# One of four feed-forwards done on tokens sorted by expert, in tiles of 128 slots, instead of every expert on every token

**Profiler page.** One profiled execution on the slowest core, in us unless ns is written; L12 is line 12 of the kernel. 1 busy time (PEld: TensorE's weight loads), 2 busy tenths in 40 slices (PEclk: granted clock), 3 DMA queues, 4 the chain that ended last, 5 costly groups with the idle time before them and its releaser, 6 DMA issues.

```text
span 552.5 us, 6698 instructions
## 1 busy us (share of the span) xinstructions
PE 503.2 (91%) x2125; PEld 316.1 (57%) x2125; DVE 388.8 (70%) x810; ACT 281.2 (51%) x472; POOL 150.9 (27%) x154
## 2 busy tenths in 40 slices
PE   5789889989988979999899999999988999889996
PEld 2467755556446746665656677777733333345663
DVE  1878447999877668656458988888853654668875
ACT  4054525775814544561164455555465868755442
POOL 1498500577776000430000038404700000000000
PEclk9999999999959999999799999999988999999999
DMA  8422100000025000110000002201000000000000
GB/s 310 185 58 59 30 1 1 1 0 1 0 81 173 15 1 1 43 44 1 0 1 1 1 30 87 57 1 30 15 0 0 1 1 1 0 1 1 1 19 19
DMA packets 9827, 17.53 MB, mean 32 GB/s; under 512 B 1217, under 2 KB 8641, under 8 KB 9538
## 3 DMA queue, kind: packets, MB, share of 16 engines
q1 hardware_dynamic: 9794, 17.12, 9.5%
HBM read 16.59 MB, written 0.52 MB: 31 GB/s over the span
## 4 chain that ended last, share of the span: by engine, by line
PE 61%; DVE 17%; ACT 12%; issue 5%; POOL 4%; DMA 1%; DVEq 0%; SPq 0%; POOLq 0%; PEldq 0%; ACTq 0%
PE ps L660 11%; PE ps L664 10%; PE ps L661 10%; PE ps L591 3%; PE ps L511 3%; PE ps L726 3%; PE ps L516 3%; PE ps L900 2%; DVE arena L1586 2%; ACT arena L1233 1%; ACT arena L1234 1%; ACT arena L1235 1%; PE ps L949 1%; POOL arena L445 1%; PE ps L564 1%
## 5 line engine op out<-in xcount | busy, mean ns | idle before, releaser
L1130 ACT ACTIVATE hidh<-arena 128x512 fp32r<-128x512 f32 x82 | 51.8, 632 | 76.4 <-DVE arena L1586 74.2
L660 PE MATMUL ps<-xnh,wh 128*128 128x512 f32 x196 | 83.5, 426 | 3.9 <-DVE arena L1577 2.3
L664 PE MATMUL ps<-xnl,wh 128*128 128x512 f32 x196 | 77.6, 396 | 0.0
L661 PE MATMUL ps<-xnh,wl 128*128 128x512 f32 x196 | 77.1, 393 | 0.0
L432 POOL CAST wh<-stage 128x384 fp32r<-128x384 f32 x49 | 25.5, 521 | 176.1 <-PE ps L664 167.3
L1586 DVE TENSOR_TENSOR arena<-ps,arena 128x512 f32<-128x512 f32 x72 | 49.5, 687 | 22.0 <-PE ps L726 21.8
L1545 DVE TENSOR_TENSOR hidl<-arena,hidh 128x512 fp32r<-128x512 f32 x82 | 58.9, 718 | 7.0 <-ACT hidh L1130 2.2
L434 POOL TENSOR_TENSOR wl<-stage,wh 128x384 fp32r<-128x384 f32 x49 | 59.2, 1207 | 3.9
L660 PEld LDWEIGHTS ps<-xnh,wh 128*128 128x128 f32 x196 | 37.1, 189 | 19.1 <-issue 10.7
L660 PE MATMUL ps<-hidh,wh 128*128 128x512 f32 x98 | 43.8, 447 | 4.6 <-ACT hidh L1130 2.5
L1123 ACT ACTIVATE arena<-ps 128x512 f32<-128x512 f32 x64 | 38.1, 599 | 17.6 <-PE ps L664 16.7
(11 more groups left out here) (248 smaller groups left out, 895.4 us busy)
## 6 DMA issues: line engine op xcount, KB each, us to landing
stage<-in_units SPq DMA_DIRECT2D x56, 192.0 KB, 2.4
w_heads<-in_heads SPq DMA_DIRECT2D x1, 1676.0 KB, 8.6
w_heads<-in_dft SPq DMA_DIRECT2D x1, 1280.0 KB, 5.8
w_a<-in_a SPq DMA_DIRECT2D x1, 580.0 KB, 8.9
xT<-in_x SPq DMA_DIRECT2D x1, 512.0 KB, 3.6
out<-xT SPq DMA_DIRECT2D x2, 256.0 KB, 2.0
w_a<-in_a SPq DMA_DIRECT2D x1, 411.5 KB, 5.0
w_base<-in_base SPq DMA_DIRECT2D x1, 336.0 KB, 4.0
```

The costliest lines, as they stand in the source:

```text
L660: mm(o, unit_part(wh, u, n), hi, start=start, stop=False)
L661: mm(o, unit_part(wl, u, n), hi, start=False, stop=False)
L664: return mm(o, unit_part(wh, u, n), lo, start=False, stop=stop)
L1130: nc.scalar.activation(hidh[:, m % 3, :], hid[:, m % 3, :], ACT.Copy).then_inc(s["hh"], 1)
```

**Starting point.**

| | before |
|---|---|
| time, median of 3 runs (lowest to highest) | 558.61 us (556.02 to 559.96) |
| the profiled execution: its own time / span of its profile | 554.48 / 552.5 us |
| busy share of the span: TensorE (PE), VectorE (DVE), ScalarE (ACT), GpSimd (POOL) | 91%, 70%, 51%, 27% |
| mean granted TensorE clock | 0.97 |

**Computes.**

```python
B, T, C, I, E = (4, 256, 128, 352, 7)        # 4*256 = 1024 tokens
def _swiglu(h, w1, w2, w3):
    return jax.nn.silu(h @ w1.T) * (h @ w3.T) @ w2.T
shared_out = _swiglu(x, sw1, sw2, sw3)
logits = jnp.clip(x @ router_w.T + routing_bias, -50.0, 50.0)
probs = jax.nn.sigmoid(logits)
topk_probs, topk_idx = jax.lax.top_k(probs, 1)
...
for e in range(n_experts):
    y = _swiglu(xf, ew1[e], ew2[e], ew3[e])
    w = jnp.where(sel == e, p, 0.0)
    switched = switched + w[:, None] * y
...
return 0.5 / total_weight * shared_out + switched / total_weight
```

**Patch.** Only the shared network's 6 steps stay in the old form. The routed experts are done on sorted tokens. The token rows (features, gate, token number: 130 words) are laid into an array of 14 x 128 slots in DRAM, `sorted_x`, in which each expert's tokens begin at a multiple of 128. A token's rank in its expert comes from 9 small matmuls with a triangular and an all-ones matrix; VectorE turns ranks into slot numbers; 8 indirect DMAs issued by GpSimd write the rows. Three loads bring the slots back. For each of 14 tiles TensorE turns the tile, multiplies it in plain fp32 by its expert's gate and up weights (the expert's offset is read from memory into a register), turns the hidden values and multiplies by the down weights; VectorE weighs the rows by the gate, and an indirect DMA writes them to their tokens' rows of `token_y` in DRAM. Two loads bring that back, it is turned and added to `xT`. The experts' fp32 weights (2.5 MB and 1.4 MB) come in two loads, which wait for the third attention; an array of empty slots is copied into `sorted_x` at the start. The first chunk's normalisation for `slots` moves behind all of this. Semaphores of the two first attentions are shared and counted on, and some buffers have other places.

```diff
+ROW = P + 2
+W13, W2 = 2 * I2, len(I2_TILES) * P
+UNUSED = 1 << 20
+READS = [(0, 1), (1, 5), (5, SLOT_TILES)]
...
+        w2 = W["heads"][:, 0:E2 * W2]
+        sorted_x = nc.dram_tensor("sorted_x", [SLOT_TILES * P, ROW], F32)
+        token_y = nc.dram_tensor("token_y", [B * T, P], F32)
...
+        w13 = part([P, E2 * W13])
+        xs = part([P, SLOT_TILES, ROW])
...
-                return [dict(gate=selector("one8", e, 2 * 8)) for e in range(E2 + 1) for _ in I2_TILES]
+                return [dict(gate=None) for _ in I2_TILES]
...
+            sp.dma_start(sorted_x.ap(), slots_dram).then_inc(S["init"], 16)
...
+            sp.wait_ge(A2["of"], 2)
+            sp.dma_start(w13, w13_dram).then_inc(S["weights"], 16)
+            sp.wait_ge(A2["o"], 2 * B)
+            sp.dma_start(w2, w2_dram).then_inc(S["weights"], 16)
+            sp.wait_ge(S["xsc"], 16 * NT)
+            for n, (a, b) in enumerate(READS):
+                sp.dma_start(xs[:, a:b, :], sorted_x.ap()[a * P:b * P, :].rearrange("(j p) c -> p j c", p=P)).then_inc(xs_loaded[n], 16)
+            sp.wait_ge(S["ysc"], 16 * SLOT_TILES)
+            for c in range(B):
+                sp.dma_start(y_tok[:, c * TPC:(c + 1) * TPC, :],
+                             token_y.ap()[c * T:(c + 1) * T, :].rearrange("(t p) c -> p t c", p=P)).then_inc(y_loaded[c], 16)
...
+            pool.wait_ge(S["init"], 16)
+            pool.wait_ge(S["xrow"], 1)
+            pool.wait_ge(S["pos"], 3)
+            for t in range(NT):
+                nc.gpsimd.indirect_dma_start(sorted_x.ap(), bass.IndirectOffsetOnAxis(ap=slot_of[:, t:t + 1], axis=0),
+                                             xrow[:, t, :], None).then_inc(S["xsc"], 16)
+            for j in range(SLOT_TILES):
+                pool.wait_ge(S["ys"], j + 1)
+                nc.gpsimd.indirect_dma_start(token_y.ap(), bass.IndirectOffsetOnAxis(ap=xs[:, j, P + 1:P + 2].bitcast(U32), axis=0),
+                                             weighed(j), None, bounds_check=B * T - 1, oob_is_err=False).then_inc(S["ysc"], 16)
...
+                    if i == 2 and n == 2:
+                        ranks()
...
+            def ranks():
+                need("sort")
+                pe.wait_ge(S["chosen"], 1)
+                pe.wait_ge(S["xrow"], 1)
+                below, every = (w("sort", n).bitcast(BF16) for n in ("below", "every"))
+                flat = chosen[:, :, :].rearrange("p t e -> p (t e)")
+                end = (NT + 1) * E2
+                mm(ps[:, 5, 0:end], below, flat, start=True, stop=False)
+                for t in range(1, NT + 1):
+                    ins = mm(ps[:, 5, t * E2:end], every, flat[:, 0:end - t * E2], start=False, stop=(t == NT))
+                ins.then_inc(S["rank"], 1)
+            def shared_gates():
+                for c in range(B):
+                    turn_gates(2, c)
+                for c in range(B):
+                    pe.wait_ge(F["gT"], B * 2 + c + 1)
+                    mm(bank(4 + c), selector("one8", E2, 2 * 8), gateT[0:2 * 8, c, :], start=True, stop=True).then_inc(F["bc"], 1)
+            def experts2():
+                s, z, N = S, SLOT_BASE, SLOT_TILES
+                at = {}
+                def turn_x(j):
+                    if j == 0:
+                        pe.wait_ge(s["gbc"], B)
+                    for n, (a, _) in enumerate(READS):
+                        if j == a:
+                            pe.wait_ge(xs_loaded[n], 16)
+                    if j >= 1:
+                        pe.wait_ge(s["xtc"], j)
+                    tr(ps[:, 4, 0:P], xs[:, j, 0:P], ident).then_inc(s["xt"], 1)
+                def gate_up(j):
+                    if j == 0:
+                        pe.wait_ge(s["at"], 1)
+                        pe.wait_ge(s["weights"], 32)
+                    a = nc.tensor.value_load(w13_at[0:1, j:j + 1], min_val=0, max_val=(E2 - 1) * W13)
+                    pe.wait_ge(s["xtc"], j + 1)
+                    if j >= 2:
+                        pe.wait_ge(F["s"], z["s"] + j - 1)
+                        pe.wait_ge(F["h"], z["h"] + j - 1)
+                    mm(bank(2 * (j % 2), I2), xsT[:, j % 2, :], w13[:, bass.ds(a, I2)], start=True, stop=True).then_inc(F["g"], 1)
+                    mm(bank(2 * (j % 2) + 1, I2), xsT[:, j % 2, :], w13[:, bass.ds(a + I2, I2)], start=True, stop=True).then_inc(F["u"], 1)
+                def turn_h(j):
+                    pe.wait_ge(F["h"], z["h"] + j + 1)
+                    if j >= 1:
+                        pe.wait_ge(s["htc"], j)
+                    for k, (lo, rows_) in enumerate(I2_TILES):
+                        ins = tr(ps[0:rows_, 5, k * P:(k + 1) * P], su[:, j % 2, lo:lo + rows_], ident)
+                    ins.then_inc(s["ht"], 1)
+                def down(j):
+                    if j == 0:
+                        pe.wait_ge(X["shared"], 2 * B)
+                    a = nc.tensor.value_load(w2_at[0:1, j:j + 1], min_val=0, max_val=(E2 - 1) * W2)
+                    pe.wait_ge(s["htc"], j + 1)
+                    if j >= 2:
+                        pe.wait_ge(s["ys"], j - 1)
+                    for k, (lo, rows_) in enumerate(I2_TILES):
+                        ins = mm(ps[:, 6 + j % 2, 0:P], hT[0:rows_, j % 2, k * P:(k + 1) * P], w2[0:rows_, bass.ds(a + k * P, P)],
+                                 start=(k == 0), stop=(k == len(I2_TILES) - 1))
+                    ins.then_inc(F["d"], 1)
+                turn_x(0)
+                for j in range(N + 2):
+                    if j < N:
+                        if j + 1 < N:
+                            turn_x(j + 1)
+                        gate_up(j)
+                    if j >= 2:
+                        down(j - 2)
+                    if 1 <= j < N + 1:
+                        turn_h(j - 1)
+                for c in range(B):
+                    keep_busy(12 if c == 0 else 0, 3)
+                    pe.wait_ge(y_loaded[c], 16)
+                    for q, t in enumerate(tiles_of(c)):
+                        ins = tr(ps[:, 4 + c, q * P:(q + 1) * P], y_tok[:, t, :], ident)
+                    ins.then_inc(s["yT"], 1)
...
             def slots():
                 s = A3
+                center(6, 0)
                 center(6, 1)
+                mean(6, 0)
 
...
+            rows()
             ffn(2, late=False)
+            shared_gates()
+            experts2()
...
+            def routed_rows():
+                act.wait_ge(S["rows"], 1)
+                nc.scalar.activation(xrow[:, :, 0:P], ps[:, 4:6, :].rearrange("p a (t c) -> p (a t) c", c=P), ACT.Copy).then_inc(S["xrow"], 1)
+                act.wait_ge(F["exp_in"], B * 3)
+                lg = logit[:, :, 0:E2]
+                nc.scalar.activation(lg, lg, ACT.Exp, scale=-1.0).then_inc(F["exp"], B)
...
+                def turned_x(j):
+                    act.wait_ge(s["xt"], j + 1)
+                    if j >= 2:
+                        act.wait_ge(F["u"], z["u"] + j - 1)
+                    nc.scalar.activation(xsT[:, j % 2, :], ps[:, 4, 0:P], ACT.Copy).then_inc(s["xtc"], 1)
+                turned_x(0)
+                for j in range(N):
+                    if j + 1 < N:
+                        turned_x(j + 1)
+                    act.wait_ge(F["g"], z["g"] + j + 1)
+                    if j >= 2:
+                        act.wait_ge(F["h"], z["h"] + j - 1)
+                    nc.scalar.activation(sg[:, j % 2, 0:I2], bank(2 * (j % 2), I2), ACT.Silu).then_inc(F["s"], 1)
...
+            def sort():
...
+                src = ps[:, 3, 0:NT * E].rearrange("p (t e) -> p t e", e=E)
+                own(v_.tensor_tensor(lg, src, per_tile(w("ffn", "rb2")), ALU.add))
+                v_.tensor_scalar(lg, lg, -50.0, 50.0, ALU.max, ALU.min).then_inc(F["exp_in"], B)
+                v_.tensor_copy(xrow[:, :, P + 1].bitcast(U32), w("sort", "token").bitcast(U32)).then_inc(S["pos"], 1)
+                dve.wait_ge(F["exp"], B * 3)
+                own(v_.tensor_scalar(lg, lg, 1.0, None, ALU.add))
+                own(v_.reciprocal(p, lg))
+                own(v_.tensor_reduce(lmax[:, :], p, AX.X, ALU.max))
+                own(v_.tensor_tensor(key, p, per_token(lmax), ALU.is_equal))
+                own(v_.tensor_tensor(key, key, per_tile(w("sort", "rank")), ALU.mult))
+                own(v_.tensor_reduce(lsum[:, :], key, AX.X, ALU.max))
+                v_.tensor_tensor(chosen[:, 0:NT, :], key, per_token(lsum), ALU.is_equal).then_inc(S["chosen"], 1)
...
+                v_.tensor_tensor(xrow[:, :, P], lmax[:, :], lrec[:, :], ALU.mult).then_inc(S["pos"], 1)
+                dve.wait_ge(S["rank"], 1)
+                rank = ps[:, 5, 0:(NT + 1) * E].rearrange("p (t e) -> p t e", e=E)
+                own(v_.tensor_tensor(full_tiles[:, :, :], rank[:, NT, :].unsqueeze(2).broadcast_to([P, E, NT]),
+                                     w("sort", "full").unsqueeze(1).broadcast_to([P, E, NT]), ALU.is_gt))
+                own(v_.tensor_reduce(n_tiles[:, :], full_tiles[:, :, :], AX.X, ALU.add))
```

(125 more changed lines are left out.)

178 lines of the change are left out of this document (116 added, 62 removed).

**Predicted.** TensorE was taken to bound the old stage. From 315, 14 tiles at 3.2 us plus 4 us end at 364; way back and normalisation reach 375.5 against 407.6, 32 us less: 526 us, range 506 to 548.

**After the run.** The edit saved 7.4% of the run time.

| | before | after |
|---|---|---|
| time, median (lowest to highest) | 557.32 us (555.62 to 559.96, 4 runs) | 513.51 us (510.80 to 514.62, 4 runs) |
| ratio to before, 95% interval | 1 | 0.9258 (0.9198 to 0.9319) |
| span of the profiled execution | 552.5 us | 510.3 us |
| mean granted TensorE clock | 0.97 | 0.957 |

The account below looks back on a forecast made before the run.

Parts of the forecast that it names:

- TensorE bounds this stage: Third feed-forward before the change: TensorE sets its length, 119.3 us for 48 steps, 2.49 us each.
- Sort about 10 us, slot numbers at 296: Stage's start: some 25 small VectorE operations, hand-overs, a copy of the rows and ranks, about 10 us; slot numbers at 296.
- Slots back between 308 and 318, tiles from 315: After the sort: eight indirect DMAs and a first load bring slots back at 308 to 318 by price; tiles begin at 315.
- The shared steps end near 308: Shared network: VectorE does the sort before its shared steps, so these end near 308 and their gates near 312.
- A tile: 2.3 us of TensorE: Routed tiles: 2.3 us of TensorE, taken as 3.2 us with register reads, waits and GpSimd's DMA.
- The way back 6 us, the normalisation 5.5 us: Stage's end: last indirect DMA, load, turn and sum add 6 us; exposed normalisation of the first chunk adds 5.5 us.
- Strongest way to slower, 5 us per indirect DMA: GpSimd's price: slots back at 338, tiles end at 408, kernel 571 us; slower by over 1% had 0.09 in all.
- Half clock in the tiles, "about 550": Routed tiles: half clock from TensorE's waits adds 2.3 us to a tile, kernel about 550 us; no chance of its own.

**Why the prediction was right, and where it missed.**

The forecast was 526 us (506 to 548), faster; the kernel takes 513.5 us, a ratio of 0.9258 (0.9198 to 0.9319). The direction and the mechanism held: dense feed-forward steps go, and sorted tiles plus chains through memory come. One term was mis-sized, the price of a tile, and two times were met by luck. "Stage" here is from the third feed-forward's first product to the end of the first normalised chunk of the next attention.

**Main cause.** Before, all 7 experts were applied to all 1024 tokens, which is 56 tiles of 128 tokens, and that took 42 of the stage's 48 steps of 2.49 us: 104.6 us, 1.87 us per tile. After, 14 tiles remain, at 2.3 us each: 32 us. So a tile became a quarter dearer (it is plain fp32, with turns of the rows and of the hidden values, in place of three fp32r products), and their number fell to a quarter. That is 72 us of the stage less. 29 us of it went back into the sort, the shared network's gates, filling and draining the tiles, the way back and the normalisation that is no longer hidden; the stage fell from 121.2 to 77.5 us, and TensorE's busy time in it from 116.7 to 63.5 us. That TensorE sets a tile's time is shown by the kernel with gate and up products issued twice in each tile: it took 529.35 us, 17.5 us over the changed kernel's 511.90 beside it, where 16.5 us of products were added. That the stage follows the number of tiles is shown by leaving out 7 of the 14: the stage was 15.8 us shorter.

**Step by step.**

- *"TensorE bounds this stage", 2.49 us per step*: held. In 345 to 384 us of the profile before, TensorE is busy for 38.70 of 39.0 us.
- *Sort about 10 us, slot numbers at 296*: the time on the clock was met (296.24 us), the length was not, and that is luck. The stage began 3.3 us later than before, 1.0 of it the turns of the token rows, which the sum left out. The first logit operation begins at 288.93 us, so the sort took 7.3 us.
- *Slots back between 308 and 318, tiles from 315*: the first load lands near 310.9 us and the first tile is turned at 314.07. Here too the late start hides a miss: counted from the stage's first product the tiles begin after 24.4 us, and the forecast had 28.6. What the first tile waits for is the shared network's gates, by 3 us; the forecast left open whether the gates or the memory come last. With the sort left out the second tile waits 0.90 us for its load.
- *The shared steps end near 308*: that is 21.6 us behind the first product, and it was 21.4. The 6 steps are 15 us of it. The rest is what the sort holds up. TensorE has no work for 3.94 us behind VectorE's sort, and soon after gets the half clock: products of 512 columns follow one another in 0.43 us instead of 0.23. With the sort left out, the granted clock stays at 1.00 in the shared steps, they take 4.6 us less (3.1 of the gap, 1.5 of the clock), and the stage is 5.3 us shorter.
- *A tile: 2.3 us of TensorE, "with register reads, waits and GpSimd's DMA (2.4 us at the plain price) I take 3.2 us"*: **this is the term that was mis-sized**. The 2.3 us were right (2.32 in the trace), and the 0.9 on top of them was nothing. The tiles with filling and draining took 38.4 us, not 14 x 3.2 + 4, or 49: 12.3 us less for the tiles, and 1.9 us more for filling and draining, which took 5.9 and not 4 us. The stage was forecast 11.6 us too long (89.1 us against 77.5): the tiles' 10.6 and the start's 4.2 too much, and 3.2 us too little for the way out. The register reads leave no gap between TensorE's products. The plain price of a DMA is its landing, which its engine does not wait for: with every tile's rows written out twice GpSimd issued one per 1.29 us and the tiles still came 2.33 us apart; with none written they came 2.32 us apart.
- *The way back 6 us, the normalisation 5.5 us*: 7.8 and 6.9 us. On the way back the last indirect DMA is issued 0.9 us after the weighing that it waits for has ended, as GpSimd is still busy with the one before; the load lands after 2.80 us and not 2.4; and the first chunk's turns take 1.15 us at the fallen clock, where four turns at the forecast's 0.11 us are 0.44. The normalisation is longer by the clock, 0.65 from 358 to 367 us. With the way back left out the kernel took 503.67 us, 8.2 less.
- *Strongest way to slower, 5 us per indirect DMA*: GpSimd can issue one every 1.29 us.
- *Half clock in the tiles, "about 550"*: from 325 to 345 us the tiles had a clock of 1.00. The half clock came elsewhere in the stage: at its start (0.50 from 289.7 to 292.4 us), behind the sort, in filling the tiles (0.79 from 314 to 322 us) and behind the way back. The sum of this rival was wrong as well: 14 times 2.3 us on top of 526 are 558.

The Trainium skill, page "DMA: Bandwidth & Descriptors", section "Anatomy of one DMA — SWDGE (gpsimd) path", fits a DMA issued by GpSimd as 2.0 us plus bytes over 436e3, and puts most of the fixed part on the receipt of the write by the target memory. For the 64 KB of one tile that fit gives an estimate of 2.15 us; the landing in the chain of waits is 2.15 us (the median of the others is 2.2 to 2.3), so the trace agrees on the total. It does not show the receipt's share: GpSimd itself is busy for 0.98 us of the 2.15. The Trainium skill, page "Perfetto Trace Analysis", section "DMA Instruction — SWDGE (GPSIMD)", says that the profiler's end of such an instruction is the end of descriptor generation and not of the data's move. That agrees with 0.98 us on GpSimd beside 2.15 us to landing, and with the doubled DMAs, which did not slow the tiles.

What stays open: how much of the sort's 4.6 us can be won. The tail of the sort (the tiles' offsets and the shared gate, 1.2 us of VectorE) stands ahead of VectorE's first two shared products, and no run moved it behind them.

**What to carry to other kernels.**

Count routed work in tiles: dense 56 against sorted 14, a sparse form may cost a quarter more per tile and about 30 us of fixed chains and still win clearly; at 2.3 us per further tile, an estimate from these runs has this one break even near 14 + 44 / 2.3, some 33 tiles. Price an indirect DMA twice, once as time of the engine that issues it (1.29 us for 128 rows of 512 bytes), which counts only if that engine sets the pace, and once as landing (2.2 us), which counts only where somebody waits, here on the way out; on the way in the shared network's gates came 3 us after the slots. In a loop whose bound engine runs without gaps, waits of the other engines are no term of the sum.

**What the runs showed of the hardware.**

- GpSimd's indirect DMAs of 128 rows: 0.98 us busy and 0.30 us between, one per 1.29 us when issued back to back, landing 2.2 to 2.4 us after issue.
- TensorE reads an offset from memory into a register twice per tile; in the steady tiles the gate product begins directly behind the turn, with no idle time in the row (timeline after: turn at 327.44, gate product at 327.55).
- After 3.94 us without work TensorE's first products of 512 columns came 0.23 us apart (298.24 to 299.47 us, granted clock 1.00), and the next ones 0.43 us apart from 299.86 us to 302.42, with a granted clock of 0.50, that is at 1.2 instead of 2.4 GHz. In a second profile of the kernel 0.50 was there from the first product behind a gap of 4.27 us. With the sort left out, and a gap of 2.07 us, the clock stayed at 1.00. The half clock is not tied to the sort alone: in the first profile it also stood from 289.70 to 292.40 us, ahead of the gap.
- Behind the 3.67 us of waiting for the way back, two fp32 products of 512 columns (four matmul instructions) took 3.73 us. In a second profile of the same kernel, with the same wait, they took 2.65 us, and 1.98 us where that wait was left out.
